# Slot feed-forward: weights in one 9 KB run for each of 128 partitions, inputs split 128 + 64, the last outputs moved on the chip, one queue

### What is the reference?

```python
xn = _rms_norm(x, norm_weight, RMS_EPS)
tok = _l2_normalize(xn)
sl = _l2_normalize(slots) * scale[:, None]
logits = jnp.einsum('sd,btd->bst', sl, tok)
dispatch_w = jax.nn.softmax(logits, axis=-1)
combine_w = jax.nn.softmax(logits, axis=-2)
y = jnp.einsum('btd,bst->bsd', xn, dispatch_w)
y = jnp.einsum('sio,bsi->bso', fc1_weight, y) + fc1_bias
y = jax.nn.gelu(y, approximate=False)
y = jnp.einsum('sio,bsi->bso', fc2_weight, y) + fc2_bias
out = jnp.einsum('bsd,bst->btd', y, combine_w)
```

### What does the change do?

- The weights are laid out on the host so that a pair's fc1 weights fill 128 partitions with one run of 9,216 bytes each: rows 0 to 127 of both slots (2 x 768 columns), then rows 128 to 191, cut in two halves of the columns, on partitions 0 to 63 and 64 to 127. Those of fc2 likewise are one run of 9,216 bytes a partition, where they were two of 4,608.
- fc1 splits its 192 inputs into 128 and 64. The first part takes 128 rows; the second runs on quarters of the array (64 rows by 64 columns), and so does the bias, which is a matmul of its own with one row, and no longer a 97th row of the input.
- All weight loads go to SyncE's queue, with two small loads for the bias.
- Pairs are taken in the order 0, 4, 8, ..., 1, 5, ...; the first 24 outputs still pass through DRAM, in three groups with one collect each, and the last 8 are moved straight from on-chip memory to their place in it.
- GELU's output is turned in contiguous blocks of 128 columns, and the dispatch has the new split of inputs.

```diff
--- before.py
+++ after.py
@@ -921,7 +921,12 @@
 PAIRS_IN = 5
 Y_BUFS = 3
 HTILES = HT
-CHUNKS = (8, 16, 24, 29, NPAIR)
+GROUPS = 4
+ORDER = [i + c for c in range(GROUPS) for i in range(0, NPAIR, GROUPS)]
+GPAIRS = NPAIR // GROUPS
+FH = F // 2
+THROUGH_DRAM = (GROUPS - 1) * GPAIRS
+REST = D - P
...
     ctx, sb, bank, sem = scope(nc)
     with ctx:
-        w1 = [sb(f"ffn_w1_{i}", [HD2 + 1, 2, 2, F]) for i in range(PAIRS_IN)]
+        w1 = [sb(f"ffn_w1_{i}", [P, 3, F]) for i in range(PAIRS_IN)]
+        b1 = [sb(f"ffn_b1_{i}", [P, 2, FH]) for i in range(PAIRS_IN)]
+        ones = sb("ffn_ones", [P, IMG])
...
         dst = sb("ffn_dispatch_stats", [SLOTS, 2, IMG])
-        yT = sb("ffn_yT", [HD2 + 1, 2, SLOTS, IMG])
...
         comb = spare[:, 0:NT * SLOTS].rearrange("p (t s) -> p t s", s=SLOTS)
-        comb2 = spare[:, NT * SLOTS:3 * NT * SLOTS].rearrange("p (t a s) -> p t a s", a=2, s=SLOTS)
+        comb2 = spare[:, NT * SLOTS:3 * NT * SLOTS].rearrange("p (t a s) -> p t a s", a=2, s=SLOTS).rearrange("p t a (s c) -> p t a s c", s=2)
...
         y_in = sem("ffn_y_in")
-        y_dram = nc.dram_tensor("ffn_y_scratch", [SLOTS, IMG, D], F32, kind="Internal").ap()
+        y_dram = nc.dram_tensor("ffn_y_scratch", [P, HIMG * D], F32, kind="Internal").ap()
...
@@ -996,36 +1003,52 @@
             def load_w1(p):
                 c = p % PAIRS_IN
                 need(sp, fc1_done, p - PAIRS_IN + 1)
-                src = a["ffn_w1"][2 * p:2 * p + 2, :, :].rearrange("s (p k) f -> p s (k f)", k=2)
-                sp.dma_start(w1[c][0:HD2, :, :, :].rearrange("p s k f -> p s (k f)"), src).then_inc(w1_in[c], 16)
-                sp.dma_start(w1[c][HD2:HD2 + 1, :, 0, :], a["ffn_b1"][2 * p:2 * p + 2, :].unsqueeze(0)).then_inc(w1_in[c], 16)
+                sp.dma_start(w1[c][:, :, :].rearrange("p k f -> p (k f)"), a["ffn_w1"][ORDER[p], :, :]).then_inc(w1_in[c], 16)
+                for h in range(2):
+                    sp.dma_start(b1[c][h * IMG:h * IMG + 1, :, :].rearrange("p s f -> p (s f)"), a["ffn_b1"][ORDER[p], h:h + 1, :]).then_inc(w1_in[c], 16)
+
+            def load_w2(p):
+                c = p % PAIRS_IN
+                need(sp, fc2_done, p - PAIRS_IN + 1)
+                sp.dma_start(w2[c][:, :, :, :].rearrange("p s c d -> p (s c d)"), a["ffn_w2"][ORDER[p], :, :]).then_inc(w2_in[c], 16)
+
+            y2s_rows = y2s[:, :, :].rearrange("p b d -> p (b d)")
 
             def store(p):
                 sp.wait_ge(y2_ready, p + 1)
-                sp.dma_start(y_dram[2 * p:2 * p + 2, :, :].rearrange("s b d -> (s b) d"), y2[p % Y_BUFS][:, :]).then_inc(y_out[p % Y_BUFS], 16)
-
-            def collect(lo, hi):
-                for c in range(Y_BUFS):
-                    sp.wait_ge(y_out[c], 16 * len(range(c, hi, Y_BUFS)))
-                for par in range(2):
-                    rows = slice(par * SLOTS + 2 * lo, par * SLOTS + 2 * hi)
-                    sp.dma_start(y2s[rows, :, :], y_dram[2 * lo:2 * hi, par * HIMG:(par + 1) * HIMG, :]).then_inc(y_in, 16)
+                src = y2[p % Y_BUFS][:, :]
+                if p < THROUGH_DRAM:
+                    out = y_dram[ORDER[p]:P:NPAIR, :].rearrange("q (b d) -> q b d", d=D)
+                    sp.dma_start(out, src).then_inc(y_out[p % Y_BUFS], 16)
+                else:
+                    out = y2s[ORDER[p]:P:NPAIR, :, :]
+                    sp.dma_start(out, src).then_inc(y_out[p % Y_BUFS], 16)
+
+            def collect(c):
+                for i in range(Y_BUFS):
+                    sp.wait_ge(y_out[i], 16 * len(range(i, (c + 1) * GPAIRS, Y_BUFS)))
+                sp.dma_start(y2s_rows[c:P:GROUPS, :], y_dram[c:P:GROUPS, :]).then_inc(y_in, 16)
...
             for p in range(PAIRS_IN):
                 load_w1(p)
+                load_w2(p)
             for p in range(NPAIR + 2):
                 if p + PAIRS_IN < NPAIR:
                     load_w1(p + PAIRS_IN)
                 if p >= 2:
+                    if p - 2 + PAIRS_IN < NPAIR:
+                        load_w2(p - 2 + PAIRS_IN)
                     store(p - 2)
-                    for lo, hi in zip((0,) + CHUNKS, CHUNKS):
-                        if p == min(hi + 3, NPAIR + 1):
-                            collect(lo, hi)
+                    c, after = divmod(p - 2, GPAIRS)
+                    if after == 2 and 1 <= c <= THROUGH_DRAM // GPAIRS:
+                        collect(c - 1)
...
             pool.wait_ge(half_set, 1)
+            nc.gpsimd.memset(ones[:, :], 1.0).then_inc(ones_set, 1)
+            pool.wait_ge(ones_set, 1)
...
             power(2, st[:, 1, :], P)
-            pool.wait_ge(pow_done, 3)
-            nc.gpsimd.memset(yT[HD2:HD2 + 1, 0, :, :], 1.0).then_inc(ones_set, 1)
-            pool.wait_ge(ones_set, 1)
...
         def _(act):
-            def load_w2(p):
-                c = p % PAIRS_IN
-                need(act, fc2_done, p - PAIRS_IN + 1)
-                src = a["ffn_w2"][2 * p:2 * p + 2, :, :].rearrange("s (p c) d -> p s (c d)", c=FC)
-                act.dma_start(w2[c][:, :, :, :].rearrange("p s c d -> p s (c d)"), src).then_inc(w2_in[c], 16)
-
-            for p in range(PAIRS_IN):
-                load_w2(p)
...
                 need(act, t_done, 2 * (p - 1))
-                nc.scalar.activation(g[j][:, :], big[j][:, 0:F], ACT.Gelu).then_inc(gelu_done, 1)
-                if p >= 3 and p + 2 < NPAIR:
-                    load_w2(p + 2)
+                nc.scalar.activation(g[j][:, :].rearrange("p (h f) -> p h f", h=2), big[j][:, :].rearrange("p (h f) -> p h f", h=2)[:, :, 0:FH], ACT.Gelu).then_inc(gelu_done, 1)
...
@@ -1129,12 +1139,16 @@
                 if q >= 2:
                     pe.wait_ge(yT_dve, 4 * (q - 1))
                     pe.wait_ge(yT_act, 4 * (q - 1))
-                for m in range(2):
-                    for t in range(2):
-                        for r in range(4):
-                            rows = slice(r * 32, (r + 1) * 32)
-                            at = (2 * m + t) * P
-                            mm = nc.tensor.matmul(rounds[q % 2][r][0:HD2, at:at + P], xn[rows, 2 * q + t, m:D:2],
+                for t in range(2):
+                    for r in range(4):
+                        rows = slice(r * 32, (r + 1) * 32)
+                        mm = nc.tensor.matmul(rounds[q % 2][r][:, t * P:(t + 1) * P], xn[rows, 2 * q + t, 0:P],
+                                              disp2[rows, 2 * q + t, :, :].rearrange("p a s -> p (a s)"), start=True, stop=True)
+                for t in range(2):
+                    for r in range(4):
+                        rows = slice(r * 32, (r + 1) * 32)
+                        for h in range(2):
+                            mm = nc.tensor.matmul(rounds[q % 2][r][h * 64:(h + 1) * 64, (2 + t) * P:(3 + t) * P], xn[rows, 2 * q + t, P:D],
                                                   disp2[rows, 2 * q + t, :, :].rearrange("p a s -> p (a s)"), start=True, stop=True)
                 mm.then_inc(y_full, 1)
...
@@ -1144,12 +1158,21 @@
             def fc1(p):
                 j, c = p % 2, p % PAIRS_IN
                 need(pe, gelu_done, p - 1)
-                pe.wait_ge(w1_in[c], 32 * (p // PAIRS_IN + 1))
-                for lo, hi in ((0, 512), (512, F)):
-                    for k, rows in ((0, HD2 + 1), (1, HD2)):
-                        for s in range(2):
-                            mm = nc.tensor.matmul(big[j][s * IMG:(s + 1) * IMG, lo:hi], yT[0:rows, k, 2 * p + s, :], w1[c][0:rows, s, k, lo:hi],
-                                                  start=(k == 0), stop=(k == 1))
+                pe.wait_ge(w1_in[c], 48 * (p // PAIRS_IN + 1))
+                slot = [2 * ORDER[p] + s for s in range(2)]
+                for h in range(2):
+                    for s in range(2):
+                        nc.tensor.matmul(big[j][s * IMG:(s + 1) * IMG, h * 512:h * 512 + FH], yT[:, 0, slot[s], :],
+                                         w1[c][:, s, h * FH:(h + 1) * FH], start=True, stop=False)
+                for s in range(2):
+                    for h in range(2):
+                        rows = slice(h * REST, (h + 1) * REST)
+                        nc.tensor.matmul(big[j][s * IMG:(s + 1) * IMG, h * 512:h * 512 + FH], yT[rows, 1, slot[s], :],
+                                         w1[c][rows, 2, s * FH:(s + 1) * FH], start=False, stop=False)
+                for s in range(2):
+                    for h in range(2):
+                        row = slice(h * IMG, h * IMG + 1)
+                        mm = nc.tensor.matmul(big[j][s * IMG:(s + 1) * IMG, h * 512:h * 512 + FH], ones[row, :], b1[c][row, s, :], start=False, stop=True)
                 mm.then_inc(fc1_done, 1)
...
                     at = k // 3 * 512 + k % 3 * P
-                    mm = nc.tensor.transpose(mid[:, at:at + P], g[j][:, k:F:FC], kept.ident[:, :])
+                    mm = nc.tensor.transpose(mid[:, at:at + P], g[j][:, k * P:(k + 1) * P], kept.ident[:, :])
...
-            pe.wait_ge(comb2_ready, 2)
```

(31 more changed lines are left out.)

### Where does the old version spend its time?

One profiled execution on the slowest core, in us unless ns is written; L12 is line 12 of the kernel. 1 busy time (PEld: TensorE's weight loads), 2 busy tenths in 40 slices (PEclk: granted clock), 3 DMA queues, 4 the chain that ended last, 5 costly groups with the idle time before them and its releaser, 6 DMA issues. The chain is left out here.

```text
span 2465.6 us, 35212 instructions
## 1 busy us (share of the span) xinstructions
PE 1952.5 (79%) x13660; PEld 1211.8 (49%) x13660; DVE 1533.3 (62%) x2742; ACT 848.9 (34%) x1336; POOL 580.6 (24%) x455
## 2 busy tenths in 40 slices
PE   5956867675665867667589999999999999994596
PEld 5722322222223534344366666666666667663485
DVE  3757989989965211111367787777777777774232
ACT  3014535343423100000145454555545454541010
POOL 0005454534521000000113132323222222323101
PEclk9977777887786978778789999999999999996698
DMA  6010000000008999951300011011101110101584
GB/s 181 1 33 0 0 0 1 0 0 0 1 0 225 259 249 252 240 109 41 79 2 25 16 40 40 11 31 40 40 2 40 40 40 1 40 2 40 166 254 133
DMA packets 55751, 164.74 MB, mean 67 GB/s; under 512 B 12150, under 2 KB 28842, under 8 KB 54858
## 3 DMA queue, kind: packets, MB, share of 16 engines
q1 hardware_dynamic: 46122, 123.26, 19.5%
q10 hardware_dynamic: 8704, 37.75, 5.9%
q0 software_dynamic: 768, 1.57, 0.2%
HBM read 153.32 MB, written 9.24 MB: 66 GB/s over the span
## 5 line engine op out<-in xcount | busy, mean ns | idle before, releaser
L1734 PE MATMUL enc_g<-s_enc_h1T,s_enc_w 96*128 96x512 f32 x576 | 262.5, 606 | 15.7 <-ACT s_enc_h1T L1564 15.7
L514 POOL TENSOR_TENSOR s_mam_dbu<-s_mam_dtu,s_mam_b 128x1536 f32<-128x1536 f32 x64 | 221.3, 3461 | 190.2 <-ACT s_mam_b L562 109.9
L815 DVE TENSOR_TENSOR_SCAN s_mam_state<-mam_da,s_mam_dbu 128x512 f32<-128x512 f32 x192 | 220.5, 1204 | 46.4 <-ACT mam_da L602 23.6
L1521 POOL TENSOR_TENSOR s_enc_var<-s_enc_var,s_enc_neg_half 128x2 f32<-128x2 f32 x96 | 67.1, 699 | 744.2 <-DVE s_enc_var L1858 744.2
L704 PE MATMUL mam_y<-s_mam_hc,s_kept_ident 128*128 128x512 f32 x384 | 222.2, 725 | 0.7 <-DVE s_mam_hc L821 0.7
L602 ACT ACTIVATE mam_da<-s_mam_dt,s_mam_decay 128x480 f32<-128x480 f32 x192 | 124.0, 660 | 251.1 <-DVE s_mam_state L815 244.4
L1744 PE MATMUL enc_g<-s_enc_w,s_enc_gT 128*128 128x192 f32 x1152 | 199.7, 330 | 1.0 <-ACT s_enc_gT L1602 0.9
L1810 DVE TENSOR_SCALAR s_enc_kbd<-s_enc_kT,s_kept_head_rows 96x512 f32<-96x512 f32 x192 | 187.0, 1041 | 15.7 <-ACT s_enc_kT L1572 15.7
L1744 PEld LDWEIGHTS enc_g<-s_enc_w,s_enc_gT 128*128 128x128 f32 x1152 | 185.9, 190 | 6.1 <-issue 2.1
L1670 PE MATMUL enc_g<-s_enc_hT,s_enc_w_qkv 96*96 96x512 f32 x384 | 173.6, 606 | 17.8 <-ACT s_enc_hT L1564 11.8
L1734 PEld LDWEIGHTS enc_g<-s_enc_h1T,s_enc_w 96*128 96x128 f32 x576 | 106.8, 192 | 146.7 <-issue 146.7
(11 more groups left out here) (324 smaller groups left out, 3643.9 us busy)
## 6 DMA issues: line engine op xcount, KB each, us to landing
s_ffn_w<-ffn_w SPq DMA_DIRECT2D x32, 1152.0 KB
s_ffn_w<-ffn_w ACTq DMA_DIRECT2D x32, 1152.0 KB, 23.1
s_enc_w<-enc_w SPq DMA_DIRECT2D x24, 576.0 KB, 8.6
s_moe_wi<-moe_wi SPq DMA_DIRECT2D x23, 576.0 KB, 5.9
s_moe_wo<-moe_wo SPq DMA_DIRECT2D x23, 576.0 KB, 5.3
s_tok_x<-x_grid SPq DMA_DIRECT2D x6, 1296.0 KB, 12.1
s_enc_rows<-enc_rows SPq DMA_DIRECT2D x12, 576.0 KB, 6.6
s_enc_w_qkv<-enc_w_qkv SPq DMA_DIRECT2D x12, 432.0 KB, 3.8
```

What stands on the lines that cost most here:

```text
L514: nc.gpsimd.tensor_tensor(dbu[s % 2][:, :, :], dtu[n % 2][:, :, :], b_sb[s % 2][:, :].unsqueeze(1).broadcast_to([P, CI, HTOK]), ALU.mult). ...
L815: nc.vector.tensor_tensor_scan(state[s % 2][:, c, :], da_bank[q % 2][:, :], dbu[s % 2][:, c, :], 0.0, ALU.mult, ALU.add).then_inc(scanned, 1)
L1521: nc.gpsimd.tensor_tensor(v, v, half[:, 0:1].broadcast_to([P, 2]), ALU.pow).then_inc(rstd1_ready if first else rstd2_ready, 1)
L1734: mm = nc.tensor.matmul(ring.bank(use)[:, :], w_1[f // 2 % 2][:, j, m * P:(m + 1) * P], h1T[:, j, :], start=(j == 0), stop=(j == 1))
```

### How fast was the old version?

| | before |
|---|---|
| time, median of 3 runs | 2452.25 us (2449.2 to 2459.29) |
| the profiled execution's own time | 2467.43 us |
| its span | 2465.6 us |
| TensorE busy, share of the span | 1952.5 us, 79% |
| VectorE / ScalarE / GpSimd busy | 62% / 34% / 24% |
| granted TensorE clock, mean | 0.874 |
| read from HBM / written | 153.32 MB / 9.24 MB |
| weight loads of this stage | 32 + 32 of 1152.0 KB |

### Did it help?

Faster: a run takes 3.5% less time than it did.

| | before | after |
|---|---|---|
| time, median | 2455.77 us (4 runs, 2449.2 to 2459.95) | 2368.62 us (4 runs, 2367.31 to 2369.61) |
| the profiled execution's own time | 2467.43 us | 2369.61 us |
| its span | 2465.6 us | 2367.1 us |
| first fc1 starts | 786.45 us | 784.2 us |
| last output of a pair is copied | 1087.38 us | 1000.90 us |

The ratio is 0.9647, with a 95% interval of 0.9621 to 0.9673: 87 us less. The two profiled executions differ by 97.8 us, more than the medians, because the one of before was 12 to 15 us above its median. In the traces 86.5 us are won up to the last copy, 2.3 of them before the first fc1 starts, and 10.9 at the end of the stage (15.8 us between copy and first matmul before, 4.9 after); what follows takes the same time within 1.2 us.

The account below looks back on a forecast made before the run. The prediction took the slot feed-forward to be bound by its weight loads. From 2452 us it took 113 (102 up to the last copy, 11 behind it), about 2340, and predicted 2342 us, range 2318 to 2390.

Parts of the forecast that it names:

- The main cause: Slot feed-forward weight loads: reshaped to 128 partitions in 9 KB runs, they go from 270 to 425 GB/s; last copy 102 us earlier.
- The cost of stores beside the loads: Slot feed-forward: stores and collects add some 1.1 us a pair to 5.55 us of loads, giving about 6.7 us.
- The base: Starting time of the whole kernel, 2452 us, from which the forecast subtracted its gains.
- The 113 us: Whole kernel: total gain forecast, 102 us up to the last output's copy and 11 us behind it.
- TensorE's step: Slot feed-forward: with weights there, TensorE starts a pair every 5.70 us; fc1's first sum keeps 1536 columns if quarters run side by side.
- The end: After the last output's copy: moving outputs on the chip under the bias matmuls takes about 5 us, not 15.8; 11 us less.
- The way to slower: Weight loads: shape doesn't matter, one queue feeds worse at 10.8 us a pair, total 2468 us; slower has chance 0.03.

### Why was the prediction right in its direction and in its cause, and 27 us off?

The forecast was 2342 us; 2368.6 was measured, from 2455.8. The main cause of the gain is that fc1's weights are sent to 128 partitions in place of 96. Of the 27 us that the forecast was off, some 16 come from the stores, which made the last copy late, and some 12 from the time it started from.

**The main cause: right.** The forecast said that the loads move faster because of their shape, and left open whether partitions or run length do it. It is the partitions. With fc1's weights sent to 128 partitions in place of 96, and short runs, both queues and the old stores kept, the kernel took 2361.9 us against 2460.5 of the kernel before, measured beside it (0.9623); with runs of 9 and 12 KB and the 96 partitions kept it took 2467.9; with two queues in place of one the changed kernel took 2370.4 in place of 2368.6. The rate with no stores beside it went from 270 to 428 GB/s, as the forecast took it from the kernel's first loads (425).

The Trainium skill's page "SBUF — State Buffer", section "Door 1: The DMA port swizzle", says that DMA bandwidth depends on how many of the 16 SBUF ports the partitions reach, and its table puts partitions 0 to 63 on eight of them and 64 to 127 on the other eight. Here the trace agrees in kind: the 20 KB rows to 64 partitions near the kernel's start moved at 210 GB/s (24 to 38 us), the rows to 128 just before at 425. By that table 96 partitions give eight ports twice the bytes of the others; an estimate from it and from the 26.6 GB/s that one engine reached is 365 GB/s for fc1's and fc2's weights together (8 x 21,504 B on a full port in 6.5 us, for 2.36 MB). Measured were 270, so the count of bytes a port explains a part only, and no run here shows the rest.

**The cost of stores beside the loads: wrong, and it was the step that failed in the sum.** The forecast took 1.1 us a pair from the kernel before, got 6.7 us a pair, and the last copy at 985 us; it came at 1000.9. The 1.1 us was measured with stores whose packets ran on all 16 engines, and where only fc1's weights were changed and the stores kept, the last copy did come at 984.8 us. The change gives the stores another destination, four rows of 32 pieces in place of 128 rows, and their 128 packets then run on four engines. By the packets' times, an engine that has stores needs 16 x 0.347 = 5.55 us for a pair's weights and 32 x 0.036 = 1.15 for the store, and by estimate up to some 7.2 with its part of the collects and the bias; the other twelve need less than 6. From 789 to 985 us the loads of the 27 later pairs took 7.3 us a pair, not 6.7, and from 880 us on the engines' share stood at 0.88 to 0.91 where it had been 1.01: SyncE's issue of a load took 3.9 us in place of 0.35, and the twelve other engines had too little to move meanwhile. That it takes long because the queues of the four engines are full fits, but no row shows a queue's filling. With each store cut into four DMAs that use all engines, all else kept, the issues were short again and the kernel took 2342.6 us. Six output buffers in place of three, which take away the wait that the profile names, left it at 2367.4.

That 2342.6 is the forecast's number is luck. There a pair took 5.8 us, TensorE's own pace, not 6.7, and the last copy came at 971.4 us, 14 us before the forecast's 985; this made up for the base, which was too low.

The Trainium skill's page "DMA: Bandwidth & Descriptors", section "Why a DMA increments its semaphore by 16 and not by 1", states the rule: the number of engines is the largest, up to 16, that divides the outermost dimension (above size one) of both access patterns. By it a destination of `[4, 32, 192]` gets four engines; this case's packet records agree (4.3 engines' worth in the shortest burst). Reading the diff with that rule would have shown it before the run.

**The base: wrong by 12 us.** The 113 us were read from a profiled execution of 2467.4 us, 11.7 above the median of 2455.8, and taken from a median of 2452.3. The profiled executions differ by 97.8 us, the medians by 87. The kernel before scatters (2447 to 2466 us in 13 runs), the changed one hardly did (2367.3 to 2369.6 in 4).

**TensorE's step: right.** The forecast had 5.70 us a pair for TensorE and fc1's quarters side by side; it is 5.81, and the quarters overlap: four matmuls take 0.8 us.

**The end: the size right, the cause half wrong.** 11 us less were forecast, 10.9 came. The forecast put them down to the move on the chip, but with the last eight outputs sent through DRAM again the end took 8.1 us, not 15.8: the move is worth 3.2 us (2.4 in the time). The rest came with the new groups and their collects, which are issued farther ahead of the last store and whose packets take 0.98 us in place of 2.3; which of the two did it stays open.

**The way to slower**, one queue with four loads a pair feeding the engines worse than two, didn't come: with two queues the time is the same.

### What carries over to other kernels?

Before run length or queues, look at how many partitions a large load fills: 96 in place of 128 cost a third of the rate here (270 GB/s in place of 413) with the engines shown as full. When a change touches a DMA's shape, look at the outermost dimension of both sides, since a small one puts all its packets on a few engines; in this profile that looked like a DMA share just below 1 beside gaps on the compute engine, and issues that took 4 us. And take a gain read from a trace off that trace's own time, not off the median.

### What did the runs show of the hardware?

- The DMA share tells nothing of the rate: engines shown at 1.02 moved 249 GB/s where fc1's weights went to 96 partitions and 423 where all went to 128. The time of one packet of known size tells it (4.5 KB in 178 ns or some 280).
- Longer runs made next to nothing faster: at full rate 4.5 KB moved at 25.9 GB/s on an engine and 9 KB at 26.6. With 96 partitions kept, the kernel with longer runs was even 0.4% slower.
- A load to 96 partitions slows what runs beside it: fc2's packets of 4.5 KB, always to 128 partitions, took some 280 ns beside it and 178 once fc1's went to 128 as well.
- 1.15 us a pair of other packets on four of the 16 engines cost the kernel 26 us over the stage: issues of loads took 3.9 us in place of 0.35 (median, 880 to 1000 us), and the share of all 16 stood at 0.9.
